# Attention in a macaron block: the order of a step's four score tiles, and where TensorE waits for their banks

### What is the reference?

```python
x = x + 0.5 * moe_ffn(layernorm(x))        # 8 experts, top 2, hidden 512
x = x + attention(layernorm(x))            # 16 heads of 64, causal
x = x + 0.5 * moe_ffn(layernorm(x))        # x: (8, 512, 128) float32

def attention(x):
    q, k, v = (einsum('ahe,bce->bach', W, x) for W in (W_Q, W_K, W_V))
    scores = einsum('bach,baCh->bacC', k, q)          # rows are keys' positions, causal lower triangle
    attn = softmax(where(causal, scores, -1e10) / sqrt(64), axis=-1)
    return einsum('aeh,bach->bce', W_O, einsum('bacC,baCh->bach', attn, v))
```

### What was edited?

Tile 0 is made first and without a release of its own, then tiles 3, 2 and 1, each with a release. The waits for the value copy and for the side work in RING_A stand ahead of tile 0, and so ahead of all four. The first release now stands for tiles 0 and 3, the third for tile 1. VectorE and ScalarE are unchanged.

```diff
                 for i in range(STEPS):
                     b, s = divmod(i, PAIRS)
                     pe.wait_ge(qk_lo_ready, 2 * (i + 1))
-                    scores(i, 3).then_inc(s_ps, 1)
-                    scores(i, 2).then_inc(s_ps, 1)
                     pe.wait_ge(v_ready, min(i + QT - 1, STEPS))
                     if i > 0:
                         ring_a_taken(i - 1)
-                    scores(i, 1)
-                    scores(i, 0).then_inc(s_ps, 1)
+                    scores(i, 0)
+                    scores(i, 3).then_inc(s_ps, 1)
+                    scores(i, 2).then_inc(s_ps, 1)
+                    scores(i, 1).then_inc(s_ps, 1)
                     if i > 1:
                         project_out(i - 2)
                     if i > 0:
```

### Where does the old version spend its time?

How to read it: one execution, slowest core, us unless ns; L and a number is a source line. 1 busy time by engine, 2 the same in 40 slices (tenths; PEclk the granted TensorE clock), 3 DMA queues, 4 the chain that set the end, 5 groups by cost and what they waited for, 6 DMA issues and landing times.

```text
span 927.1 us, 25311 instructions
## 1 busy us (share of the span) xinstructions
PE 887.2 (96%) x7882; PEld 779.3 (84%) x7882; DVE 778.9 (84%) x3083; ACT 704.7 (76%) x2040; POOL 279.8 (30%) x328
## 2 busy tenths in 40 slices
PE   7989999989999999999999999999999999998995
PEld 6889999868888888787888888888888788998995
DVE  8878888779798899799889889979989987785666
ACT  3777667587878888778888887878787877886881
POOL 5777203132121022222322312310200103666452
PEclk9999999999999999999999999999999999999998
DMA  9777656165566566556556666555554564556758
GB/s 239 232 219 238 192 157 197 59 158 142 162 158 174 149 183 162 166 146 172 152 165 155 163 164 153 159 160 155 153 160 133 171 175 142 159 164 205 206 161 232
DMA packets 141300, 157.43 MB, mean 170 GB/s; under 512 B 35328, under 2 KB 108832, under 8 KB 141168
## 3 DMA queue, kind: packets, MB, share of 16 engines
q1 hardware_dynamic: 128256, 135.53, 52.0%
q0 software_dynamic: 8352, 18.17, 7.7%
q10 hardware_dynamic: 4560, 2.12, 0.8%
HBM read 97.53 MB, written 58.23 MB: 168 GB/s over the span
## 4 chain that ended last, share of the span: by engine, by line
PE 29%; ACT 28%; DVE 17%; DMA 11%; issue 10%; POOL 3%; SPq 2%; DVEq 1%; POOLq 0%; ACTq 0%
ACT arena L1126 17%; PE psum L2380 9%; DVE arena L1955 6%; ACT arena L1136 4%; PE psum L2331 3%; DMA arena<-inv_dram 3%; PE psum L2333 3%; PE psum L2332 3%; DMA inv_dram<-inv_sum 3%; POOL x_slots L852 2%; PE psum L2353 2%; ACT k_hi L1115 2%; ACT arena L1120 2%; DMA y_all<-turned_dram 2%; PE psum L2495 2%
## 5 line engine op out<-in xcount | busy, mean ns | idle before, releaser
L1126 ACT ACTIVATE arena<-arena,neg_max 128x512 f32<-128x512 f32 (+3 forms) x512 | 283.2, 567 | 111.5 <-DVE neg_max L1955 111.5
L1955 DVE CUSTOM_DVE_ANT_0 arena<-psum,causal 128x512 f32<-128x512 f32 (+3 forms) x512 | 213.5, 483 | 2.2 <-PE psum L2495 1.9
L1069 ACT ACTIVATE arena<-psum,b_t 128x256 f32<-128x256 f32 (+1 forms) x336 | 120.7, 442 | 36.9 <-PE psum L2333 27.4
L871 POOL DMA_INDIRECT arena<-y_tiles,y_at x64 | 61.5, 960 | 270.2 <-PE psum L2495 188.4
L2380 PE MATMUL psum<-w_sb,arena 128*128 x1136 | 141.8, 277 | 0.1
L2380 PEld LDWEIGHTS psum<-w_sb,arena 128*128 128x128 f32 x1136 | 135.1, 193 | 0.5 <-issue 0.5
L852 POOL DMA_INDIRECT x_slots<-xr,slot x64 | 61.9, 967 | 232.2 <-PE psum L2495 188.3
L1985 DVE TENSOR_TENSOR arena<-psum,arena 128x512 f32<-128x512 f32 x64 | 69.1, 1080 | 46.2 <-PE psum L2559 34.2
L1126 ACT ACTIVATION_READ_ACCUMULATOR arena<-arena,neg_max 128x1 f32 x512 | 104.4, 204 | 0.0
L1136 ACT ACTIVATE arena<-psum 128x512 f32<-128x512 f32 x192 | 99.1, 583 | 0.3 <-PE psum L2536 0.3
L2550 PE MATMUL psum<-arena 128*64 128x384 f32 (+2 forms) x768 | 97.0, 388 | 0.6 <-ACT arena L1136 0.6
(11 more groups left out here) (363 smaller groups left out, 2005.8 us busy)
## 6 DMA issues: line engine op xcount, KB each, us to landing
turned_dram<-arena SPq DMA_DIRECT2D x252, 128.0 KB
y_all<-turned_dram SPq DMA_DIRECT2D x63, 512.0 KB, 5.1
arena<-inv_dram SPq DMA_DIRECT2D x128, 128.0 KB, 3.4
w_raw<-in_L_ffn_W_dram SPq DMA_DIRECT2D x60, 256.0 KB
xg<-x_slots SPq DMA_DIRECT2D x43, 144.0 KB
arena<-in_L_ffn_W_dram SPq DMA_DIRECT2D x24, 256.0 KB
arena<-y_rows SPq DMA_DIRECT2D x16, 256.0 KB, 4.9
y_tiles<-y_all SPq DMA_DIRECT2D x27, 128.0 KB, 1.9
```

The lines of the kernel that those rows point to most:

```text
L1069: ins = act.activation(h_t[side(f, n)][:, k, 0:rows], H_BANKS[side(f, n)][k // 2][:, k % 2 * rows:(k % 2 + 1) * rows], ACT.Relu, bias=b1_t ...
L1126: ins = act.activation(prob_tile(i, h, t), prob_tile(i, h, t), ACT.Exp, scale=-1.0, bias=neg_max[i % 2][:, h, t:t + 1], accum_out=row_sum[ ...
L1955: ins = dve.tensor_tensor_reduce(out=prob_tile(i, h, t), in0=score_tile(t, h), in1=causal[:, SEQ - (t + 1) * P:SEQ], scale=-1.0, scalar=-2 ...
```

### What were the times without the change?

| | |
|---|---|
| time, median of 3 runs | 926.85 us (925.77 to 928.23) |
| time of the profiled execution | 928.85 us |
| its span | 927.1 us |
| TensorE matmul busy | 887.2 us (96%) |
| VectorE busy | 778.9 us (84%) |
| ScalarE busy | 704.7 us (76%) |
| GpSimd busy | 279.8 us (30%) |
| score matmuls (line 2495), first and last start | 181.0 and 763.9 us |
| mean granted TensorE clock | 0.993 |

### What happened to the run time?

Run time stayed within half a per cent, up by 0.44%.

The changed kernel takes 931.72 us (median; 928.7 to 935.82) against 928.23 us of the kernel before, timed beside it: ratio 1.0044, 95% interval 1.0029 to 1.0059. It is slower by 0.44%, about 4.1 us.

A forecast was written before the change was run, and what follows sets the result against it. The prediction took TensorE to bound the attention stage, with VectorE and ScalarE nearly as tight. Its terms, -2 + 2 + 0.5 us, were called no change, giving 927.5 us, range 920 to 934.

The forecast's parts named there:

- hidden weight load: Attention stage, TensorE: output projection's weight load better hidden behind the 256-column tile; 0 to 5 us saved, -2 in the sum.
- late maximum: VectorE's first maximum in a step: 512-column tile ends later, most steps hide it; 0 to 5 us lost, +2 in the sum.
- strongest way to slower: 512-column tile seen 0.15 us late in every step, maxima and exponentials setting the period: 9.6 us, 936 us; slower had 0.32.
- wait for the value copy: Ahead of all scores on TensorE: 0.5 us of slack in the step read; perhaps 1 us lost, +0.5 in the sum.
- the price: TensorE's scores: the 512-column tile's weight load now stands behind the 128-column tile; counted within 0 to 0.08 us saved per step.
- The banks' other wait: Attention stage: project-out's wait and the banks of the later work were said to see no change; no size given.

### Why was the prediction right, and where its terms were wrong?

The forecast was 927.5 us with a range of 920 to 934, from a kernel at 926.85 us; beside the changed kernel, which took 931.72 us, that kernel took 928.23. So the time lies inside the range, but the forecast was +0.65 us and the measured loss is 4.1 us, 0.44%. The likeliest single case, 0.35, was no change within 0.3%; slower had 0.32. That the range holds the result is partly luck: it was 14 us wide against terms of at most 5 us, and the terms missed in ways that the sum (-2 for a hidden weight load, +2 for a late maximum, +0.5 for a wait) does not show. It did not even hold the forecast's own strongest way to slower, 936 us.

**The main cause.** TensorE has no time to spare in this stage (79.43 us busy of 80), and the change made the scores of all four tiles wait for things that only two of them need. With the wait for the value copy (ScalarE's copy of the next values out of a bank that those two tiles use) alone put ahead of all scores, old order kept, the kernel took 927.76 us against 925.62: ratio 1.0027 (1.0011 to 1.0043), over half of the 1.0050 that the whole change cost beside it. With both waits ahead and the old order the kernel took 937.94 us against 932.66 in an earlier comparison, ratio 1.0059 (1.0039 to 1.0078), no less than the change's. In the trace of the changed kernel one such copy ends at 505.10 + 0.61 = 505.71 and the first score starts at 505.86, while TensorE's earlier work had ended at 505.75 and it would normally have begun 0.065 us before that.

**The wait for the value copy: the mechanism was named, its size missed.** The forecast gave it "perhaps 1 us in all", and 0.5 in the sum, from one step in which the copy ended 0.5 us before the scores. That step was no odd one: in the trace of the kernel before, the median of that slack is 0.6 us. But a middle value says nothing of the short end. In 9 of 60 steps the copy ended after the first score had already begun, by up to 0.1 us, and in three more it ended less than 0.15 us ahead, which is what the signal from ScalarE to TensorE takes here; in a second trace of the same kernel it was 17 steps and four. There the 1.3 us of the two wide tiles covered it. The stage's first two steps were overlooked: there the copy ends 0.71 and 0.47 us behind the first score. Waiting for it holds the first step's scores up by 0.85 us and the second's by 0.6 us, of which 0.5 to 0.8 us are left by the third step. Measured, the term is 2.5 us (1.0 to 4.0).

**The hidden weight load: wrong.** The forecast said that the load for the output projection is better hidden behind the 256-column tile, 0 to 5 us saved in all. From the last pair of score matmuls (one for each head) to the output projection it is 0.20 us behind the 128-column pair (633.82 to 634.02) and 0.21 us behind the 256-column pair (638.47 to 638.68). So the handover got no shorter. The forecast also named the price, the 512-column tile behind the 128-column one, but put it too low. Behind the 128-column tile the first pair of a wider one takes 0.05 us more than the next: 0.28 against 0.23 us for the 512-column tile of the changed kernel (636.95, 637.23, 637.46). Before, no score tile stood behind the short one. Swapping only the two short tiles, with no wait moved, puts the 256-column tile there; its first pair takes 0.17 us against 0.12, and from first score to projection it is 2.12 us, where it was 2.07 before and is 2.11 after the change. Why the first pair is late is not shown. Pairs of 128 columns follow each other every 0.11 us, twice what 128 columns more cost a wider pair (0.23 us for 512 columns, 0.175 for 384), at the full granted clock, 2.4 GHz. The Trainium skill, page "TensorE: Matmul & The Clock Gate", section "LDWEIGHTS (loading the stationary operand)", gives a load of 128 columns as 128 / 1.2 = 107 ns, whatever its rows. The 0.11 us between the pairs fit it if the two loads of a pair run side by side; the records of single loads last 0.19 us, so this trace does not show the figure by itself. The sign of this term was wrong; in time it is small, 1.0013 (0.9992 to 1.0034) for the swap alone and 1.6 us by difference, neither told apart from zero.

**The late first maximum: small in the trace, not timed by itself.** The forecast put it at 0 to 5 us, and at 9.6 us as its strongest way to slower. The 512-column tile ends 0.33 us later, and in undisturbed steps the maximum starts 1.33 us behind the first score; before, it started at 1.22 in the earliest of them, when VectorE was done dividing and inverting, and later than that in over half. So all but one of these steps lose 0.11 us at most. The kernel with both waits ahead and that tile first, as before, lost no less than the changed one, so the late maximum is not needed to explain the loss. Delaying the release further, to a maximum at 1.54 us, left the undisturbed step at 8.86 to 8.88 us and yet cost 1.0039 (1.0013 to 1.0065). Where that went is open: in it TensorE's matmuls waited 6.7 us for the transposed tile on its way over DRAM, against 3.7 to 5.8 us in three kernels timed beside it.

**The banks' other wait: said to see no change, and not quite so.** The side work in RING_A holds TensorE in the changed kernel too, 0.4 us in each of three steps behind the turned rows. Put ahead alone this wait gave 1.0006 (0.9986 to 1.0025).

**Where gaps went.** Over the same 61 steps the gaps ahead of the scores grew by 3.8 us, the time from first score to projection, with the waits inside it, by 1.9 us, and the stage by 3.6 us; in a second pair of traces it was 4.2, 1.3 and 4.1 us. So 1.4 to 2.1 us came back further on in the steps. In the first pair TensorE's matmuls waited 2.2 us before and 0.8 us after for the transposed tile from DRAM, but in the second pair 1.5 and 2.4 us, so it is not always there that they come back. One profiled execution doesn't rank these kernels.

What stays open: how the cost beyond the value copy splits between order and side work. Neither alone is clear of zero, and the kernel with both waits and the old order was not timed beside the changed one. The two waits apart multiply to 1.0033 and together, in another comparison, gave 1.0059; whether that is noise or the two waits acting on each other is not shown.

### What carries over to other kernels?

On an engine that is busy all the time, a wait belongs right ahead of the first instruction that needs it; work that doesn't need it is the cover, and here 1.3 us of two wide tiles covered a copy that in 9 of 60 steps ended only after they had begun. Read the slack of a moved wait over all steps, the first ones above all, and not from one: the step that was read had 0.5 us, close to the median, and nine of 60 had less than none. Before counting on an order to hide a weight load, compare the starts behind a short and a long matmul, both where the long one is to stand and where the short one goes: here the first was 0.20 against 0.21 us, and the second cost 0.05 us.

### What did the runs show of the hardware that was not expected?

From the end of a ScalarE instruction to the start of the matmul that waited for it are 0.14 to 0.15 us (182.65 to 182.79, 505.71 to 505.86). From the modelled end of the 512-column tile's last score pair to the VectorE instruction that waited for it, it is only 0.03 to 0.05 us (in the changed kernel the tile is done 1.29 to 1.30 us behind the first score, and the first maximum starts at 1.33). The interval between the last pair of two-head score matmuls and the first matmul of the output projection is 0.20 us behind 128 columns and 0.21 us behind 256 columns. And the first pair of a tile that stands behind the 128-column tile takes 0.05 us more than its second: 0.28 against 0.23 us for 512 columns, 0.17 against 0.12 for 256.
